# Direct SBUF copies for the second batch entry's stacks, an earlier load of small weights, and a new order of work

### What does this kernel compute?

```python
mod = (_silu(L0_c) @ L0_wmod).reshape(L0_c.shape[0], 6, 1, -1)
sa, ca, ga, sb, cb, gb = (mod[:, 0], mod[:, 1], mod[:, 2], mod[:, 3], mod[:, 4], mod[:, 5])
ga = (2 * (ga >= 0) - 1) * jnp.maximum(jnp.abs(ga), 0.25)
gb = (2 * (gb >= 0) - 1) * jnp.maximum(jnp.abs(gb), 0.25)
h = _layernorm(x, axis=-1) * (1 + ca) + sa
x = x + ga * _L0_attn_ref(h, W_dq, W_uq, W_dkv, W_uk, W_uv, W_o)
h = _layernorm(x, axis=-1) * (1 + cb) + sb
x = x + gb * _L0_ffn_ref(h, router_w, expert_bias, w1, w2, w3, sw1, sw2, sw3)

# in _L0_attn_ref
k_eff = (W_dq.T @ W_uq.T @ W_uk).reshape(nh, hs, kvl)
v_eff = (W_uv.T @ W_o.T).reshape(kvl, nh, hs).transpose(1, 0, 2)
c_kv = x @ W_dkv.T
q = (x @ W_dq.T @ W_uq.T).reshape(B, T, nh, hs).transpose(0, 2, 1, 3)
q_lat = jnp.einsum('bhtd,hdl->bhtl', q, k_eff)
attn = jnp.einsum('bhtl,bsl->bhts', q_lat, c_kv) / math.sqrt(hs)
attn = jax.nn.softmax(jnp.where(causal_mask[None, None], -jnp.inf, attn), axis=-1)
ctx = jnp.einsum('bhts,bsl->bhtl', attn, c_kv)
y = jnp.einsum('bhtl,hld->bhtd', ctx, v_eff).transpose(0, 2, 1, 3).reshape(B, T, C)
```

### What was edited?

The three parts of the second entry (b = 1) no longer go through DRAM: each part of q and of k is copied from SBUF into the stacks by three DMAs, 18 in all. The buffer of the parts is doubled, one half for even and one for odd entries, with a semaphore for the stores of each. The four small weights are loaded ahead of wmod. The products of the residual gates (g_rows) move from ahead of the first transposes of x (x_t) to behind them, just ahead of the second entry's. The calendar is drawn up anew, with 22 pairs of dummy matmuls where there were 40; the head of the program has fewer and narrower ones. The special order of the max units is kept for the first entry alone.

```diff
-HALVED = (0,)
-ORDER = (0, 1, 4, 5, 6, 7, 2, 3, 8, 9, 10, 11)
+DIRECT = (1,)
+COPIES = 2 * PARTS * PARTS
+
+FIRST = (0, 1, 4, 5, 6, 7, 2, 3, 8, 9, 10, 11)
 
 
 
 TURN = {
...
-    "max": ((508, 517, 526, 549, 556, 570, 602, 612, 621, 644, 659, 674), (837, 847, 855, 887, 893, 904, 917, 931,
-        953, 959, 974, 985), (1202, 1213, 1222, 1255, 1262, 1276, 1286, 1300, 1313, 1342, 1361, 1369), (1461, 1498,
...
-    "exp": ((808, 813, 831, 862, 866, 899, 910, 927, 966, 970, 999, 1012), (1165, 1172, 1190, 1228, 1232, 1268,
...
-    "store": ((280, 311, 338), (466, 486, 506), (695, 740, 770), (1013, 1059, 1093), (1316, 1347, 1368), (1593,
-        1645, 1676), (2069, 2098, 2125), (2362, 2458, 2509)),
...
-    "warm": ((185, 193, 202, 219, 227, 236, 262, 272, 280, 293, 302, 310, 319, 337, 345, 363, 371, 380, 405, 414,
-        422, 431, 439, 456, 465, 482, 491, 499, 562, 577, 585, 594, 627, 635, 650, 665, 680, 689, 697, 706),),
...
-    "up": ((1418, 1443, 1570, 1588, 1652, 1690, 1736, 1851, 1892), (1920, 1963, 1996, 2051, 2075, 2141, 2195, 2251,
...
-    "g_rows": (178,),
-    "x_t": (210, 354, 473, 761, 1065, 1517, 1762, 2228),
-    "part1": (267, 410, 655, 973, 1288, 1575, 2055, 2348),
-    "stack": (386, 655, 973, 1276, 1532, 1900, 2254, 2557),
-    "send": (2188, 2488, 3075, 3715, 3953, 4351, 4587, 4838),
...
+    "max": ((467, 478, 504, 511, 517, 531, 543, 555, 567, 579, 596, 611), (697, 707, 716, 733, 742, 772, 778, 785,
+        800, 810, 836, 869), (982, 1001, 1009, 1021, 1059, 1065, 1091, 1102, 1108, 1132, 1144, 1150), (1196, 1226,
...
+    "exp": ((749, 791, 796, 818, 832, 860, 864, 884, 893, 933, 937, 977), (1072, 1086, 1097, 1115, 1128, 1139,
...
+    "store": ((280, 308, 336), (477, 541, 605), (698, 719, 741), (790, 862, 884), (952, 999, 1061), (1195, 1267,
+        1308), (1727, 1796, 1831), (2366, 2395, 2422)),
...
+    "warm": ((266, 294, 302, 321, 329, 350, 358, 367, 393, 402, 410, 419, 587, 602, 618, 626, 635, 644, 661, 670,
+        680, 688),),
...
+    "up": ((1283, 1331, 1429, 1487, 1552, 1590, 1761, 1798, 1858), (1876, 1919, 1944, 1983, 2017, 2092, 2158, 2185,
...
+    "g_rows": (338,),
+    "x_t": (189, 341, 451, 724, 875, 1119, 1655, 2292),
+    "part1": (267, 398, 509, 776, 938, 1181, 1713, 2352),
+    "stack": (387, 0, 822, 1020, 1217, 1403, 1883, 2474),
+    "send": (2157, 2453, 3408, 3864, 3977, 4406, 4663, 4880),
...
-TICKS = 4839
+TICKS = 4881
...
+def stacked_by(b):
+
+    return sum((1 + PARTS) * DMA for n in range(b + 1) if n not in DIRECT)
+
+
+def stored_by(b):
+
+    return sum(2 * PARTS * DMA for n in range(b % 2, b + 1, 2) if n not in DIRECT)
...
-        qk_parts = sb("qk_parts_sb", [128, 2, PARTS, T], BF16)
+        qk_parts = sb("qk_parts_sb", [128, 2, 2, PARTS, T], BF16)
...
-            sp.dma_start(wm[:], wmod).then_inc(S["ld_mod"], DMA)
             for dst, src in ((wuq, W_uq), (wdq, W_dq), (wuk, W_uk), (wdkv, W_dkv)):
                 sp.dma_start(dst[:], src).then_inc(S["ld_small"], DMA)
+            sp.dma_start(wm[:], wmod).then_inc(S["ld_mod"], DMA)
...
             def store(b, i):
                 sp.wait_ge(S[("part1", "part2", "part3")[i]], at(b, 1))
-                sp.dma_start(q_dram[b, :, i], qk_parts[:, 0, i, :]).then_inc(S["qk_stored"], DMA)
-                sp.dma_start(k_dram[b, i].rearrange("d h t -> (d h) t"), qk_parts[:, 1, i, :])\
-                  .then_inc(S["qk_stored"], DMA)
+                q, k = qk_parts[:, b % 2, 0, i, :], qk_parts[:, b % 2, 1, i, :]
+                if b not in DIRECT:
+                    sp.dma_start(q_dram[b, :, i], q).then_inc(S[f"qk_stored{b % 2}"], DMA)
+                    sp.dma_start(k_dram[b, i].rearrange("d h t -> (d h) t"), k).then_inc(S[f"qk_stored{b % 2}"], DMA)
+                    return
+                for n in range(PARTS):
+                    sp.dma_start(q_stack[24 * n + i:24 * n + 24:PARTS, ring(b)].rearrange("d (h t) -> d h t", t=T), q)\
+                      .then_inc(S[f"copied{b}"], DMA)
+                    sp.dma_start(k_stack[24 * i + n:24 * i + 24:PARTS, ring(b)].rearrange("d (h t) -> d h t", t=T), k)\
+                      .then_inc(S[f"copied{b}"], DMA)
 
             def stack(b):
-                sp.wait_ge(S["qk_stored"], at(b, 6 * DMA, 6 * DMA - 1))
+                sp.wait_ge(S[f"qk_stored{b % 2}"], stored_by(b))
                 wait(sp, S["s2_ready"], (b - RING + 1) * UNITS)
-                wait(sp, S["stacked"], b * 4 * DMA)
-                if b - 1 in HALVED:
-                    sp.wait_ge(S["stacked_late"], (HALVED.index(b - 1) + 1) * 4 * DMA)
-                halves = ("stacked", "stacked_late") if b in HALVED else ("stacked",)
-                n = SPAN // len(halves)
-                for half, stacked in enumerate(halves):
-                    src = k_dram[b].rearrange("j d h t -> (j d) (h t)")[:, half * n:(half + 1) * n]
-                    sp.dma_start(k_stack[0:ROWS, ring(b, half * n, n)],
-                                 src.unsqueeze(1).to_broadcast([PARTS * HS, PARTS, n])).then_inc(S[stacked], DMA)
-                    src = q_dram[b].rearrange("d i h t -> (d i) (h t)")[:, half * n:(half + 1) * n]
+                wait(sp, S["stacked"], stacked_by(b - 1))
+                if b == 2:
+                    sp.wait_ge(S["stacked_late"], (1 + PARTS) * DMA)
+                reads = 1 if b else 2
+                n = SPAN // reads
+                for r in range(reads):
+                    stacked = S["stacked" if r == 0 else "stacked_late"]
+                    src = k_dram[b].rearrange("j d h t -> (j d) (h t)")[:, r * n:(r + 1) * n]
+                    sp.dma_start(k_stack[0:ROWS, ring(b, r * n, n)],
+                                 src.unsqueeze(1).to_broadcast([PARTS * HS, PARTS, n])).then_inc(stacked, DMA)
+                    src = q_dram[b].rearrange("d i h t -> (d i) (h t)")[:, r * n:(r + 1) * n]
                     for j in range(PARTS):
-                        sp.dma_start(q_stack[24 * j:24 * j + 24, ring(b, half * n, n)], src)\
-                          .then_inc(S[stacked], DMA)
+                        sp.dma_start(q_stack[24 * j:24 * j + 24, ring(b, r * n, n)], src).then_inc(stacked, DMA)
...
                 for b, _ in due(t, "stack"):
-                    stack(b)
+                    if b not in DIRECT:
+                        stack(b)
...
-                    wait(act, S["qk_stored"], b * 6 * DMA)
-                    a.activation(qk_parts[:, :, 0, :], P_FRONT[:].rearrange("p (s t) -> p s t", s=2), ACT.Copy)\
+                    wait(act, S[f"qk_stored{b % 2}"], stored_by(b - 2))
+                    if b - 2 in DIRECT:
+                        act.wait_ge(S[f"copied{b - 2}"], COPIES * DMA)
+                    a.activation(qk_parts[:, b % 2, :, 0, :], P_FRONT[:].rearrange("p (s t) -> p s t", s=2), ACT.Copy)\
...
-                m = ORDER[u]
+                m = FIRST[u] if b == 0 else u
...
-            def keep_busy(n):
+            def keep_busy(n, width=4):
 
                 for _ in range(n):
-                    mm(P_DOWN[:].rearrange("p (h k) -> p h k", k=128), ident_bf[:],
-                       ident_bf[:].unsqueeze(1).to_broadcast([128, 4, 128]), start=True, stop=True)
-
-            keep_busy(8)
+                    mm(P_DOWN[:, 0:width * 128].rearrange("p (h k) -> p h k", k=128), ident_bf[:],
+                       ident_bf[:].unsqueeze(1).to_broadcast([128, width, 128]), start=True, stop=True)
+
+            keep_busy(5)
+
             pe.wait_ge(S["ld_c"], DMA)
             tr(bank[0][:, 0:B], c_sb[:], ident[0:B, 0:B]).then_inc(S["c_ready"], 1)
             pe.wait_ge(S["ld_small"], 4 * DMA)
             tr(bank[1][0:32, 0:128], wuq[:], ident[:]).then_inc(S["t_setup"], 1)
-            keep_busy(2)
+            keep_busy(2, 2)
             pe.wait_ge(S["e_setup"], 1)
             mm(bank[2][:, 0:128], wdq[:], wuqT[:], start=True, stop=True)
             mm(bank[2][:, 128:256], wuqT[:], wdq[:], start=True, stop=True).then_inc(S["t_setup"], 1)
-            keep_busy(2)
+            keep_busy(2, 2)
             pe.wait_ge(S["e_setup"], 2)
             mm(bank[1][0:32, 128:256], wuk[:], w_q[:], start=True, stop=True).then_inc(S["t_setup"], 1)
-            keep_busy(2)
             pe.wait_ge(S["m_silu"], 1)
             pe.wait_ge(S["ld_mod"], DMA)
             for n, s in enumerate((0, 1, 3, 4)):
                 last = mm(bank[4][:, n * B:n * B + B], wm[:, s * C:(s + 1) * C], c_silu[:], start=True, stop=True)
             last.then_inc(S["mod_ready"], 1)
+            keep_busy(1, 2)
             pe.wait_ge(S["e_setup"], 3)
             mm(bank[3][:, 0:128], wdkv[:], k_effT[:], start=True, stop=True).then_inc(S["t_setup"], 1)
 
...
                 if u == 0:
-                    pe.wait_ge(S["stacked"], b * 4 * DMA + 4 * DMA)
-                if u == UNITS // 2 and b in HALVED:
-                    pe.wait_ge(S["stacked_late"], (HALVED.index(b) + 1) * 4 * DMA)
-                u = ORDER[u]
+                    if b in DIRECT:
```

(129 more changed lines are left out.)

### What does the profiler show before the change?

One profiled execution on the slowest core, in us unless ns is written; L12 is line 12 of the kernel. 1 busy time (PEld: TensorE's weight loads), 2 busy tenths in 40 slices (PEclk: granted clock), 3 DMA queues, 4 the chain that ended last, 5 costly groups with the idle time before them and its releaser, 6 DMA issues.

```text
span 263.6 us, 6263 instructions
## 1 busy us (share of the span) xinstructions
PE 248.0 (94%) x2025; PEld 185.6 (70%) x2025; DVE 168.9 (64%) x460; ACT 126.0 (48%) x290; POOL 162.4 (62%) x330
## 2 busy tenths in 40 slices
PE   6999984997999999999999999999999999999993
PEld 2655642665576777888887778878778787798772
DVE  1632851572487878787857677887775756778651
ACT  2235114274555866266366562654656367343320
POOL 2669243255744758539784774785577879576464
PEclk9999997597599999999999999999999999999998
DMA  6435589832721691864517400410320050040220
GB/s 178 127 104 139 117 193 248 152 78 62 183 81 26 153 256 36 211 175 117 124 47 259 104 0 7 127 55 4 86 81 20 5 183 0 5 159 22 76 106 20
DMA packets 22163, 27.20 MB, mean 103 GB/s; under 512 B 3412, under 2 KB 18660, under 8 KB 21124
## 3 DMA queue, kind: packets, MB, share of 16 engines
q1 hardware_dynamic: 20796, 26.35, 37.8%
q10 hardware_dynamic: 1336, 0.46, 0.7%
HBM read 22.25 MB, written 4.27 MB: 101 GB/s over the span
## 4 chain that ended last, share of the span: by engine, by line
PE 58%; DVE 5%; issue 2%; POOL 1%; ACT 1%; POOLq 0%; DVEq 0%; ACTq 0%
PE bank L950 21%; PE bank L966 10%; PE bank L903 4%; PE bank L925 4%; PE bank L921 3%; PE bank L888 3%; PE bank L908 2%; PE bank L884 2%; PE bank L936 2%; PE bank L880 2%; PE bank L876 2%; PE bank L1031 1%; DVE hidden L735 1%; DVE act_g L723 1%; DVE mx L702 1%
## 5 line engine op out<-in xcount | busy, mean ns | idle before, releaser
L702 DVE TENSOR_REDUCE mx<-bank 128x2 f32<-128x512 f32 (+1 forms) x96 | 64.6, 687 | 33.2 <-PE bank L888 19.6
L950 PE MATMUL bank<-h2T,w_up 128*128 128x256 f32 x288 | 75.6, 386 | 1.5 <-DVE hidden L735 1.5
L560 ACT ACTIVATE probs<-bank 128x512 f32<-128x512 f32 x96 | 54.9, 594 | 35.0 <-PE bank L903 18.6
L464 POOL TENSOR_SCALAR_AFFINE_SELECT probs<-probs 128x256 f32<-128x256 f32 (+1 forms) x96 | 45.3, 484 | 28.9 <-ACT probs L560 28.1
L491 POOL TENSOR_TENSOR gated<-hidden,gate_wide 128x256 f32<-128x256 f32 x64 | 46.1, 731 | 19.5 <-PE bank L966 8.6
L950 PEld LDWEIGHTS bank<-h2T,w_up 128*128 128x128 f32 x288 | 49.1, 190 | 9.1 <-issue 4.7
L587 ACT ACTIVATE g_tanh<-bank 128x256 f32<-128x256 f32 x72 | 27.6, 383 | 45.6 <-PE bank L950 45.3
L966 PE MATMUL bank<-w_down,gated 128*128 128x128 f32 x256 | 37.7, 280 | 0.1
L723 DVE SCALAR_TENSOR_TENSOR act_g<-g_tanh,bank 128x256 f32<-128x256 f32 x72 | 29.7, 414 | 10.8 <-ACT g_tanh L587 10.6
L966 PEld LDWEIGHTS bank<-w_down,gated 128*128 128x128 f32 x256 | 33.2, 191 | 3.0 <-POOL gated L491 1.1
L735 DVE TENSOR_TENSOR hidden<-bank,act_g 128x256 f32<-128x256 f32 x72 | 30.2, 419 | 2.2 <-PE bank L966 0.6
(11 more groups left out here) (127 smaller groups left out, 337.2 us busy)
## 6 DMA issues: line engine op xcount, KB each, us to landing
gate_wide<-gate_rows SPq DMA_DIRECT2D x16, 512.0 KB, 4.7
k_stack<-k_parts SPq DMA_DIRECT2D x7, 576.0 KB
q_stack<-q_parts SPq DMA_DIRECT2D x21, 192.0 KB
q_parts<-qk_parts_sb SPq DMA_DIRECT2D x24, 64.0 KB
k_parts<-qk_parts_sb SPq DMA_DIRECT2D x24, 64.0 KB
w_up<-in_L_ffn_w SPq DMA_DIRECT2D x2, 512.0 KB, 6.0
res_gates<-res_gate_rows SPq DMA_DIRECT2D x8, 128.0 KB, 3.2
out<-o_sb SPq DMA_DIRECT2D x8, 128.0 KB, 1.9
```

What stands on the lines that cost most here:

```text
L464: g.affine_select(out=v, in_=v, compare_op=ALU.is_ge, fill=0.0, base=0, pattern=[[0, 4 if u % 3 == 2 else 2], [1, 128]], channel_multiplie ...
L560: a.activation(probs[:, u % 6, :], P_EXP[u % 2][:], ACT.Exp, scale=SCALE).then_inc(S["s2_exp"], 1)
L702: v.tensor_reduce(dst, max_bank(b, u)[0][:].rearrange("p (h k) -> p h k", h=n), AX.X, ALU.max)\
L950: last = mm(P_UP[m % 2][:, w * T:(w + 1) * T], w_up[:, e, w, :], h2T[:, b % 2], start=True, stop=True)
```

### What were the times without the change?

| what | before |
|---|---|
| time, median of 2 runs | 264.2 us (263.2 to 265.2) |
| the profiled execution: its own time, its span | 265.33 us, 263.6 us |
| TensorE (PE) busy | 248.0 us, 94% |
| VectorE (DVE), ScalarE (ACT), GpSimd (POOL) busy | 168.9, 126.0 and 162.4 us |
| chain that ended last, by engine | PE 58%, DVE 5%, issue 2% |
| mean granted TensorE clock | 0.956 |

### What did the forecast say?

TensorE was taken to bound the kernel, with time to gain in its first 80 us: 264.2 - 1 (weights, gates) - 3.5 (pause) - 5 (clock) + 2 (later experts) = about 257 us, range 249 to 266.

### Did it help?

Change in run time: +2.9%.

The changed kernel takes 272.3 us (median of 11 runs, 270.56 to 276.42) where the kernel before takes 265.55 us on the same chip (median of 10); the ratio is 1.0286, with a 95% interval of 1.0229 to 1.0343. It is 2.9% slower. The profiled execution has a span of 271.2 us, 7.6 us more than before.

A forecast was written before the change was run, and what follows sets the result against it.

The forecast's parts named there:

- what bounds the kernel is TensorE: Whole kernel: TensorE is hardly ever idle after its first 80 us, so the end is its start plus fixed matmul work.
- a third entry that comes earlier: Head: the second buffer of the parts removes ScalarE's 4.5 us wait for the stores, so the third entry comes earlier.
- The first pause will be filled, 3 to 4 us: TensorE's wait between the first entry's maxima and exponentials is filled by the second entry's maxima, gaining 3 to 4 us.
- About half of the clock's loss will go, 5 us: First 80 us: about half of what TensorE loses to its lower clock goes, 5 us.
- Eighteen issues at 0.45 us, 8 us of SyncE: Second entry's direct copies into the stacks: 18 issues cost SyncE some 8 us, with no store and reload in series.
- The small weights and the gates save 1 us: Moving the small weights and the gates saves perhaps 1 us.
- Perhaps 2 us come back later: Later part: perhaps 2 us are lost again, as experts of entries 2 to 7 run later behind the attention.
- The strongest way to the other side, 270 us: Fewer dummies lower the head's clock, pauses reappear elsewhere, late experts lengthen the tail: 270 us; slower by any way 0.10.

### Why was the prediction wrong?

The forecast was 257 us (249 to 266), faster by over 2%; the kernel took 272.3 us, 2.9% slower than before.

- **The main cause.** The new order issues the reload of the fourth entry's stacks (1.15 MB, at 59.89 us) ahead of the second entry's maxima rows (24 KB, at 62.47 us), where the old order had the rows 2.6 us ahead of the reload. The rows then stand until 68.8 us and take 8.5 us from issue to use, TensorE waits for 5.22 us, and its granted clock is 0.50 from 67.8 to 81.5 us. A lead of 5 us at 65 us becomes a lag of 5 us at 85 us. With only these rows sent ahead of that reload, the kernel took 265.92 us, 1.0075 of the kernel before (1.0028 to 1.0123), and the wait was 0.15 us.
- **The step that failed: "what bounds the kernel is TensorE".** The forecast added up TensorE's pauses and its lower clock, took 3.5 us off for a filled pause and 5 us for the clock, and had no term for the transfers that the new order asks for earlier. A filled pause, or a third entry that comes earlier, is a gain only if the transfers keep up. A reload of an entry's stacks in one piece (1.15 MB) takes 9.5 to 11.5 us from issue to use wherever TensorE waits for one: 47.98 to 58.38 us in the changed kernel, 46.30 to 57.82 and 63.86 to 73.39 us with the rows sent first, 30.61 to 40.29 us with the copies undone. In the stretch from 40 to 90 us, three such reloads and the maxima rows follow each other, and TensorE's order walks into them one after the other. Filling one wait shows the next: with the rows first, 3.33 us for the fourth entry's stacks; with dummies there too, 2.73 us for the third entry's rows, and 1.0113 of the kernel before (1.0069 to 1.0157). That is where the expected gain went, as far as the traces show; no run took all of these waits away. The forecast did not read the sign of it that stood in the profile before: the DMA engines were already 0.85 busy from 40 to 50 us.
- **"The first pause will be filled, 3 to 4 us": right.** TensorE's busy time from 40 to 50 us rose from 6.92 to 9.55 us, and at 50 us the changed kernel was 3 to 4 us ahead.
- **"About half of the clock's loss will go, 5 us": wrong.** No run shows the term of 5 us that the forecast takes off; what the runs showed in its place is a clock that was lower still. Taken as 10 us times what the granted clock of a stretch is short of 1.00, an estimate, the granted clocks of 40 to 90 us, 0.83, 0.88, 0.67, 0.50 and 0.93, are worth 1.7 + 1.2 + 3.3 + 5.0 + 0.7 = 11.9 us, and the earlier trace rows by the same reckoning 3.7 + 1.4 + 3.5 + 1.6 = 10.2 us. The clock fell from 1.00 to 0.50 at 40.5, 57.6 and 67.8 us, each time in or just behind a wait for a transfer.
- **"Eighteen issues at 0.45 us, 8 us of SyncE": too low.** They took 0.65 us each, 11.7 us from 24.59 to 36.34 us, and the data was in use at 40.45 us. With the copies undone it was in use at 40.29 us. Leaving out DRAM saved nothing on this path. It is not the loss either: with the copies undone the kernel took 273.58 us, 1.0421 of the kernel before (1.0338 to 1.0504).
- **"The small weights and the gates save 1 us": lost to the clock.** The first entry's projections start 1.0 us earlier (11.98 against 13.01 us), whichever of the head's changes did it. But TensorE is at the lower clock there until 20 us, against 5 us in the kernel before (the last section has the durations that show it), and they end at the same time (14.03 and 14.04 us). The first entry's maxima start at 26.5 us in both kernels.
- **"Perhaps 2 us come back later": the size about right, by luck.** The reason given was that the experts run later. From 85 to 230 us TensorE was busy for 140.95 of 145 us, against 144.50 us before, and 2.80 us of the 3.55 us more idle time are again a wait for maxima rows, those of the third entry, which again went out behind a reload where the old order sent them ahead of it. With the second entry's rows sent first that later wait was gone, and the lag still grew by about 1.5 us between 90 and 230 us; which stage of the new order costs this was not tried.
- **The strongest way to the other side, 270 us, came near in time and was right in part.** It said that with fewer dummy matmuls the clock falls in the head as well, that pauses reappear elsewhere, and that the tail gets longer. The clock in the head did stay low for longer, at a price estimated at about 1 us (two runs of the same head in which it was at 1.00 for 3.4 us reached the first maxima 1.0 us earlier), and pauses did reappear. But they were waits for transfers: twelve more pairs of dummies in the longest wait held the clock at 0.98 to 1.00 from 60 to 80 us, and the kernel still took 268.57 us, 1.019 of the kernel before (1.009 to 1.029). The tail was no longer: the lag was 7.8 us at 230 us and 7.6 us at the end.

ScalarE's own queue gave the rows no way past the reload on SyncE's: they took 8.5 us from issue to use behind it in the changed kernel (62.47 to 70.95 us), and 2.9 us with the reload held back (60.99 to 63.92 us). From 62.5 to 68.8 us none of the rows' 99 packets ran, though ScalarE had issued them by 63.2 us, while 1.09 MB moved for SyncE's queue. What held them until then, no run here shows.

### What carries over to other kernels?

When a change lets TensorE ask for data earlier, read the DMA rows of the same stretch as closely as TensorE's: here the engines were 0.85 busy from 40 to 50 us before the change, and 1.15 MB took 9.5 to 11.5 us from issue to the instruction that waits for it. See whether a small transfer on the critical path is issued behind a large one that merely comes next: here 24 KB took 8.5 us from issue to use behind 1.15 MB and 2.9 us ahead of it, and a semaphore that makes the large one wait brought 2.1% back. Price the wait with the clock that may go with it (0.50 from 67.8 to 81.5 us here), and do not count a filled pause as gained before the next wait has been looked for.

### What did the runs show of the hardware that was not expected?

In the head of the changed kernel, with fewer dummy matmuls, TensorE's instructions take twice as long until about 20 us: four dummy matmuls of 512 columns take 1.89 us at 16.22 us, and six of them 1.46 us at 21.15 us. Yet the view gives a granted clock of 1.00 for both stretches. The packed trace of this run has its first record of the clock at 20.0 us (at 5.0 us in the kernel before), and the view gives 1.00 for the 10 us ahead of it all the same. The stretch and one pair of matmuls in the changed kernel, then the same pair in the kernel before:

```profile
10.00:20.00 10.00, 9.46 (x26) 4.82 (x27) 3.12 (x15) 2.97 (x6) 5.84 (x12) 1.00 0.43 104
```

```profile
11.98 1.19 PE L1032 MATMUL bank<-hT,w_qT 128*128 128x256 f32 x2 [0.54 <-ACT hT L621]
```

```profile
13.01 0.59 PE L1006 MATMUL bank<-hT,w_qT 128*128 128x256 f32 x2
```

In the run with w_down moved, whose head is the same, the clock does have records there: 1.00 from 5.4 us, 0.50 from 8.8 to 19.0 us. The same pair takes the same 1.19 us in it:

```profile
10.00:20.00 10.00, 9.47 (x30) 4.45 (x28) 2.80 (x13) 2.96 (x6) 6.40 (x13) 0.55 0.43 104
```

```profile
10.89 1.19 PE L1032 MATMUL bank<-hT,w_qT 128*128 128x256 f32 x2 [0.53 <-ACT hT L621]
```

So 1.19 us goes with a granted clock of 0.50, and in these heads the durations are the safer witness. The lower clock does not look free here. In the run with w_down moved, and in the one with the rows first and dummies in the second wait, where 1.00 held from about 5.5 to 9 us, the first matmuls of the maxima came 1.0 us earlier (25.66 and 25.69 us) than the same ones in the changed kernel (26.70 us). In the four other runs, where the pairs of matmuls from 5.5 us on take as long as in the changed kernel, they came at 26.30 to 27.44 us. What decides in which of the two ways the head runs, no run here shows.

The 18 issues from SBUF to SBUF also took longer on SyncE (0.61 to 0.65 us each) than the reload's three for q_stack (1.34 us for the three at 48.84 us, 0.45 us each); the reload's one for k_stack took 0.81 us.
